# A fourth score bank for the grouped attention, with one shared bank for the dense tiles beside it

**Profiler page.** The page is one execution under the profiler, slowest core; times in us unless marked ns, Lnnn a source line. Parts: engine busy times, 40 slices in busy tenths (PEclk is TensorE's granted clock), DMA queues, the critical chain, the costliest instruction groups (busy, mean ns, idle before and its releaser), DMA issues.

```text
span 2536.1 us, 43160 instructions
## 1 busy us (share of the span) xinstructions
PE 2406.8 (95%) x13984; PEld 1629.8 (64%) x13984; DVE 1754.9 (69%) x4221; ACT 1212.6 (48%) x3463; POOL 843.4 (33%) x1251
## 2 busy tenths in 40 slices
PE   5889999999999999987899999999999999999996
PEld 3556666666666666654666666566666666788885
DVE  5677888887787778879377877868787877312222
ACT  2355444544444544445356657675666656211111
POOL 2333344444444434432144444443333434000000
PEclk9899999999999999998999999999999998999998
DMA  9234221222232212222222122322212242701101
GB/s 346 95 109 110 101 75 68 93 76 101 84 109 84 101 63 73 80 92 79 100 97 101 51 81 93 117 68 80 101 41 91 70 172 81 278 34 71 38 17 38
DMA packets 101613, 238.34 MB, mean 94 GB/s; under 512 B 19688, under 2 KB 23784, under 8 KB 96784
## 3 DMA queue, kind: packets, MB, share of 16 engines
q1 hardware_dynamic: 101392, 235.60, 26.2%
HBM read 155.28 MB, written 80.30 MB: 93 GB/s over the span
## 4 chain that ended last, share of the span: by engine, by line
PE 71%; DVE 17%; issue 5%; DMA 3%; ACT 2%; POOL 1%; SPq 0%; DVEq 0%; ACTq 0%; POOLq 0%
PE bank L1655 32%; PE bank L233 13%; PE bank L249 8%; PE bank L272 8%; PE bank L665 5%; DVE lay_lut_w L648 4%; PE bank L237 3%; DVE lay_nmax L287 3%; DVE lay_pt L319 2%; DMA h_work<-lay_hh 2%; DVE lay_eq L631 1%; ACT lay_w L334 1%; PE bank L477 1%; PE bank L1704 1%; DVE lay_x L385 1%
## 5 line engine op out<-in xcount | busy, mean ns | idle before, releaser
L347 POOL TENSOR_SCALAR lay_w<-lay_w,lay_rs 128x128 f32<-128x128 f32 (+3 forms) x1024 | 680.9, 674 | 1235.5 <-DVE lay_rs L300 1235.2
L334 ACT ACTIVATE lay_w<-bank,lay_nmax 128x128 f32<-128x128 f32 (+3 forms) x1024 | 542.7, 530 | 802.2 <-DVE lay_nmax L287 782.4
L287 DVE TENSOR_REDUCE lay_nmax<-bank 128x1 f32<-128x128 f32 (+3 forms) x1024 | 493.2, 483 | 296.4 <-PE bank L237 292.5
L249 PE MATMUL bank<-all_ident,lay_w 128*128 128x128 f32 x2560 | 458.9, 279 | 24.1 <-DVE lay_pt L319 11.3
L648 DVE SCALAR_TENSOR_TENSOR lay_lut_w<-lay_eq,lay_lut,lay_lut_w 128x528 f32<-128x528 bf16 x480 | 406.7, 847 | 1.7
L249 PEld LDWEIGHTS bank<-all_ident,lay_w 128*128 128x128 f32 x2560 | 305.3, 143 | 76.5 <-issue 35.0
L317 ACT ACTIVATE lay_pt<-bank 128x128 f32<-128x128 f32 (+3 forms) x768 | 320.9, 418 | 64.9 <-PE bank L249 64.7
L233 PE MATMUL bank<-lay_kt,lay_qt 64*128 64x128 f32 (+3 forms) x1024 | 261.1, 491 | 22.9 <-ACT lay_w L334 21.8
L233 PE MATMUL bank<-lay_m_kt,lay_m_qt 32*128 32x256 f32 (+3 forms) x1024 | 252.0, 483 | 11.1 <-ACT lay_w L334 10.2
L1655 PE MATMUL bank<-lay_f_h,lay_f_w 128*128 128x512 f32 (+1 forms) x1056 | 256.0, 395 | 0.0
L1655 PEld LDWEIGHTS bank<-lay_f_h,lay_f_w 128*128 128x128 f32 (+1 forms) x1056 | 196.0, 187 | 43.6 <-issue 0.6
(11 more groups left out here) (157 smaller groups left out, 2998.0 us busy)
## 6 DMA issues: line engine op xcount, KB each, us to landing
h_work<-lay_hh SPq DMA_DIRECT2D x60, 512.0 KB, 3.0
lay_h<-h_work SPq DMA_DIRECT2D x15, 2048.0 KB, 8.0
x_work<-lay_x SPq DMA_DIRECT2D x24, 1024.0 KB, 4.7
lay_x<-x_work SPq DMA_DIRECT2D x24, 1024.0 KB, 5.9
w_work<-lay_lut_w SPq DMA_DIRECT2D x32, 528.0 KB, 3.1
lay_f_w<-w_work SPq DMA_DIRECT2D x11, 1536.0 KB, 11.8
lay_m_h<-h_work SPq DMA_DIRECT2D x8, 2048.0 KB, 8.0
lay_lut_w<-in_idx_dram SPq DMA_DIRECT2D x32, 264.0 KB, 2.8
```

What stands on the lines that cost most here:

```text
L249: mm = pe.transpose(self.bank[self.TURNED[u % len(self.TURNED)]][:, to * P:(to + 1) * P], self.w[:, u % self.WR, m * P:(m + 1) * P], self. ...
L287: dve.tensor_reduce(self.nmax[:, u % self.SMALL:u % self.SMALL + 1], self.scores(u)[:, 0:n * P], AX, ALU.max, negate=True).then_inc(self.s ...
L334: act.activation(self.w[:, u % self.WR, 0:n * P], self.scores(u)[:, 0:n * P], ACT.Exp, bias=self.nmax[:, k:k + 1], accum_out=self.sums[:, ...
L347: pool.tensor_scalar(w, w, self.rs[:, k:k + 1], 1.0, ALU.mult, ALU.mult).then_inc(self.s_norm, 1)
```

**Timings so far.**

| what | number |
|---|---|
| time, median of 3 | 2536.68 us |
| the profiled execution's own time | 2538.1 us |
| its span | 2536.1 us |
| TensorE (PE) busy | 2406.8 us, 95% |
| VectorE (DVE) busy | 1754.9 us, 69% |
| ScalarE (ACT) busy | 1212.6 us, 48% |
| GpSimd (POOL) busy | 843.4 us, 33% |
| mean granted clock of TensorE | 0.978 |
| ACT copy of a turned query tile, L1223, 128x512 | mean 599 ns |

**Reference program.**

```python
x = L0_attn_hidden_states                        # (4, 512, 512)
h = layernorm(x) * (1 + ca) + sa
x = x + ga * teacher(h, wq, wk, wv, wo)          # grouped attention: the stage of the change
h = layernorm(x) * (1 + cb) + sb
x = x + gb * ffn0(h, ...)                        # an attention of 16 heads
x = x + ga1 * attn1(mod(x), Wq, Wk, Wv, Wo)      # an attention of 16 heads
x = x + gb1 * swiglu(mod(x), lut, gate_idx, up_idx, down_idx)

def teacher(hs, wq, wk, wv, wo):
    q, k, v = heads(hs @ wq.T), heads(hs @ wk.T), heads(hs @ wv.T)
    q, k = rope(q), rope(k)                      # x * cos + rotate_half(x) * sin
    scores = causal(q @ k.T / sqrt(64))          # k, v repeated 4 times
    return (softmax(scores) @ v) @ wo.T
```

**Patch.** In the grouped stage the scores rotate through banks 0, 1, 2 and 7. All of `q`, `kv`, `o` and the query transposes now share bank 6 in one order; `kv` of the prologue (iteration -1) keeps bank 7. The key transposes and the norm's transposes go to the value bank, 5, between two groups of values. ScalarE copies `q` into `qn` and the keys and values into `kn` and `v`, at the end of its odd steps; RoPE on VectorE then works in place in SBUF, with one semaphore wait inside. The transposes and parts of the norm move to other steps.

```diff
-    SCORES = (0, 1, 2)
+    SCORES, MORE = (0, 1, 2), (0, 1, 2, 7)
+    def scores_free(self, pe, u):
+        if u < self.first:
+            if u >= len(self.MORE):
+                pe.wait_ge(self.s_exp, u - len(self.MORE) + 1)
+            elif u == len(self.MORE) - 1:
+                self.new_bank(pe)
+        else:
+            pe.wait_ge(self.s_exp, max(u - len(self.SCORES) + 1, self.first))
...
-    SIDE = {6: (("q", 0), ("q", 1), ("q", 2), ("n", 0), ("q", 3), ("n", 2), ("o", 0), ("o", 1), ("o", 2), ("o", 3)),
-            7: (("kv", 0), ("kv", 1), ("kv", 2), ("n", 1), ("kv", 3), ("n", 3)) + tuple(("t", n) for n in range(NT))}
-    O_AT, T_AT, N_AT = (18, 22, 26, 30), (18, 20, 22, 24, 26, 28), (11, 13, 15, 17)
+    SIDE = (("q", 0), ("kv", 0), ("q", 1), ("kv", 1), ("q", 2), ("kv", 2), ("q", 3), ("kv", 3),
+            ("t", 0), ("o", 0), ("t", 1), ("o", 1), ("t", 2), ("o", 2), ("t", 4), ("o", 3))
+    TURNS = (("q", 0), ("q", 1), ("q", 2), ("k", 0), ("q", 3), ("k", 1))
+    O_AT, T_AT, N_AT = (18, 22, 26, 30), (16, 20, 24, 26, 28, 28), (10, 12, 18, 20)
+    def side_of(it, kind, n):
+        if kind == "n" or kind == "t" and TURNS[n][0] == "k":
+            return bank[fl.VALUES]
+        return bank[7 if kind == "kv" and it == -1 else 6]
...
-    G_SHIFT_AT, G_SPLIT_AT = (12, 14, 16, 18), (13, 15, 17, 19)
+    G_SHIFT_AT, G_SPLIT_AT = (11, 13, 19, 21), (12, 14, 20, 22)
...
+            def take_q(it, t):                       # ScalarE
...
+                act.wait_ge(s_q, TT * i + t + 1)
+                act.activation(qn[:, t, :], side_of(it, "q", t)[:, :], ACT.Copy).then_inc(s_qe, 1)
+            def take_kv(it, t):
...
+                act.wait_ge(s_kv, n + 1)
+                act.activation(kn[:, t, :, 0, :], src[:, 0:KC].rearrange("p (g e) -> p g e", e=HD), ACT.Copy).then_inc(s_ke, 1)
+                act.activation(v[:, n % V_RING, :], src[:, KC:2 * KC], ACT.Copy).then_inc(s_ke, 1)
...
+                    t, z = divmod(gs, 4)             # after exp, turned tile and value bank of the step
+                    if t < TT and z == 1:
+                        take_q(gi, t)
+                    if t < TT and z == 3:
+                        take_kv(gi, t)
...
-            def rope(t, src, dst, c0, heads):        # VectorE
+            def rope(t, x4, c0, heads):
-                dve.tensor_tensor(dst, x4, cs[:, None, :].to_broadcast([P, heads, HD]), ALU.mult)
                 dve.tensor_tensor(r4[:, :, 0:HALF], x4[:, :, HALF:HD], ...)
-                return dve.tensor_tensor(r4[:, :, HALF:HD], x4[:, :, 0:HALF], ...)
+                dve.tensor_tensor(r4[:, :, HALF:HD], x4[:, :, 0:HALF], ...).then_inc(s_rot, 1)
+                roped[0] += 1
+                dve.wait_ge(s_rot, roped[0])
+                return dve.tensor_tensor(x4, x4, cs[:, None, :].to_broadcast([P, heads, HD]), ALU.mult)
...
-                        rope(t, bank[7][:, 0:KC], kn[:, t, :, 0, :], QC, GC)
-                        dve.tensor_copy(v[:, n % V_RING, :], bank[7][:, KC:2 * KC]).then_inc(s_rkv, 1)
+                        dve.wait_ge(s_ke, 2 * n + 1)
+                        rope(t, kn[:, t, :, 0, :], QC, GC).then_inc(s_rkv, 1)
...
             def gqa_free(it, kind, n):               # TensorE: the side bank's last reader
+                if kind == "t" and TURNS[n] == ("k", 0):
+                    if it >= 0:
+                        pe.wait_ge(fl.s_ot_lo, KT * it + 2)
+                    return
...
-                        pe.wait_ge(s_rq, TT * i + n + 1)
+                        pe.wait_ge(s_qe, TT * i + n + 1)
-                        pe.wait_ge(s_rkv, TT * i + n + 1)
+                        pe.wait_ge(s_ke, 2 * (TT * i + n + 1))
...
+                    if m == 0 and g % KT < 2 and nrm is not None:      # before a group of values
+                        pe.wait_ge(nrm.s_h, KT * q + 2 * (g % KT + 1))
+                    if m == 0 and g % KT == 2 and i + 1 < ITS:
+                        pe.wait_ge(s_qt, NT * (i + 2))
```

More of the change, by code:

```diff
@@ L116 @@
     PAIR = 5 * S
-    new_slot = None
+    new_slot = new_bank = None
     def __init__(self, c, bank, segments, gap, lag, pt, w, consts):
@@ L188, in scores @@
     def scores(self, u):
-        return self.bank[self.SCORES[u % len(self.SCORES)]]
+        banks = self.MORE if u < self.first else self.SCORES
+        return self.bank[banks[u % len(banks)]]
+    def scores_free(self, pe, u):
[6 more added lines that the diff above has]
+            pe.wait_ge(self.s_exp, max(u - len(self.SCORES) + 1, self.first))
     def by_act(self, u):
@@ L229, in pe_scores @@
             rows = slice(n_in * hd, (n_in + 1) * hd)
-            if v >= len(self.SCORES):
-                pe.wait_ge(self.s_exp, v - len(self.SCORES) + 1)
+            self.scores_free(pe, v)
             pe.matmul(self.scores(v)[:, 0:n * P], q(h)[rows, i * P:(i + 1) * P], k(h)[rows, k0 * P:(k0 + n) * P],
@@ L756, in build_layers @@
     s_x1 = at("s_x1", 142336, [P, TT, D])
-    s_x3 = at("s_x3", 103424, [P, TT, D])
+    s_tmp3 = at("s_tmp3", 105472, [P, 2, 4 * D])[:, :, 0:D]
+    s_x3 = at("s_x3", 103424, [P, TT, 2 * D])[:, :, 0:D]
     s_part = at("s_part", 158720, [P, 2, D])
@@ L790, in build_layers @@
     s_q, s_kv, s_rq, s_rkv = c.sem("q"), c.sem("kv"), c.sem("q_roped"), c.sem("kv_roped")
+    s_qe, s_ke, s_rot = c.sem("q_out"), c.sem("kv_out"), c.sem("rotated")
     s_qadd, s_kadd, s_tr, s_qt = c.sem("q_added"), c.sem("k_added"), c.sem("tr"), c.sem("qt_out")
@@ L803, in build_layers, with last_bank @@
     s_mh, s_pj, s_ev, s_vs = c.sem("m_h"), c.sem("pj"), c.sem("pj_out"), c.sem("vsum")
+    def last_bank(eng):
+        eng.wait_ge(s_ke, 2 * TT)
+    fl.new_bank = last_bank
     pieces = [(raw_q[:, k, :], wq[:, :, k, :]) for k in range(KT)]
@@ L809, in build_layers @@
     NPC = len(pieces)
-    SIDE = {6: (("q", 0), ("q", 1), ("q", 2), ("n", 0), ("q", 3), ("n", 2), ("o", 0), ("o", 1), ("o", 2), ("o", 3)),
-            7: (("kv", 0), ("kv", 1), ("kv", 2), ("n", 1), ("kv", 3), ("n", 3)) + tuple(("t", n) for n in range(NT))}
-    NQT = HC // 2
-    O_AT, T_AT, N_AT = (18, 22, 26, 30), (18, 20, 22, 24, 26, 28), (11, 13, 15, 17)
+    SIDE = (("q", 0), ("kv", 0), ("q", 1), ("kv", 1), ("q", 2), ("kv", 2), ("q", 3), ("kv", 3),
[6 more added lines that the diff above has]
+        return bank[7 if kind == "kv" and it == -1 else 6]
     def gqa_jobs():
@@ L928, in first_of @@
         first.x = first.xn = xs[q]
+        first.tmp = s_tmp3 if q == B - 1 else res.tmp
         first.hh = h[:, :, :, :].rearrange("p z k s -> p k z s") if q == 0 else hh
-        first.banks = bank[2:6] if q < 2 else [bank[6], bank[7]] * 2
+        first.banks = bank[2:6] if q < 2 else [bank[fl.VALUES]] * KT
         return q
@@ L943, in norm_of @@
         norm.xn, norm.tmp = (raw_q, raw_kv.rearrange("p (s k) n -> p s (k n)", s=2)) if q < B - 1 else (res.x, res.tmp)
-        norm.banks = [bank[6], bank[7]] * 2 if q < B - 2 else [bank[fl.VALUES]] * KT
+        norm.banks = [bank[fl.VALUES]] * KT
         if q == LAST_Q:
@@ L1218, in take_turn @@
                 act.wait_ge(s_tr, NT * i + n + 1)
-                src = bank[6 if ("t", n) in SIDE[6] else 7]
-                if n >= NQT:
-                    act.activation(kt[:, i % 2, n - NQT, :], src[:, :], ACT.Copy).then_inc(s_qt, 1)
-                else:
-                    act.activation(qt[:, i % 2, n, :], src[:, :], ACT.Copy, scale=HD ** -0.5).then_inc(s_qt, 1)
+                src = side_of(it, "t", n)
+                kind, m = TURNS[n]
+                if kind == "k":
+                    act.activation(kt[:, i % 2, m, :], src[:, :], ACT.Copy).then_inc(s_qt, 1)
+                else:
+                    act.activation(qt[:, i % 2, m, :], src[:, :], ACT.Copy, scale=HD ** -0.5).then_inc(s_qt, 1)
+            def take_q(it, t):
+                i = target(it, "q")
+                if i is None:
+                    return
+                if t == 0 and i >= 1:
+                    act.wait_ge(s_tr, NT * i)
+                act.wait_ge(s_q, TT * i + t + 1)
+                act.activation(qn[:, t, :], side_of(it, "q", t)[:, :], ACT.Copy).then_inc(s_qe, 1)
+            def take_kv(it, t):
+                i = target(it, "kv")
+                if i is None:
+                    return
+                n = TT * i + t
+                src = side_of(it, "kv", t)
+                act.wait_ge(s_kv, n + 1)
+                act.activation(kn[:, t, :, 0, :], src[:, 0:KC].rearrange("p (g e) -> p g e", e=HD), ACT.Copy).then_inc(s_ke, 1)
+                act.activation(v[:, n % V_RING, :], src[:, KC:2 * KC], ACT.Copy).then_inc(s_ke, 1)
             def take(it, j):
@@ L1323, in _ @@
                 if g is not None:
+                    if g == KT + 1:
+                        act.wait_ge(first.s_t, KT * B)
                     if g == ITS * KT:
@@ L1381, in split @@
                 dve.tensor_tensor(dst[:, 1], raw_w, dst[:, 0].bitcast(F32), ALU.subtract).then_inc(s_lo, 1)
-            def rope(t, src, dst, c0, heads):
```

(80 more changed lines are left out.)

**Outcome.** New time over old: 1.0665, so slower.

The changed kernel takes 2703.39 us (median of 4 runs, 2700.31 to 2713.65) against 2536.42 us before (2531.03 to 2537.17). The ratio is 1.0665, interval 1.0652 to 1.0678: 167 us or 6.65% slower.

The account below looks back on a forecast made before the run. The prediction took TensorE to bound the grouped stage, busy 196.5 of 200 us. It summed 2537 - 12 + 29 + 8 to about 2562 us, then forecast 2556 us because one sample carries the large term; range 2524 to 2582 us.

Parts of the forecast that it names:

- TensorE bounds the stage, so the change can win little: Grouped stage: TensorE, busy 196.5 of 200 us, keeps all its work, so only its waits can be won, 12 us at most.
- The bound on the gain: Grouped stage: 7.4 us of scores waiting for an exponential plus 4.8 us of norm transposes waiting for RoPE, 12 us at most.
- A query tile must wait for ScalarE's copy of keys and values: Bank 6 handover: copies behind the step's second exponential hold the query tile about 0.9 us, 32 times, 29 us.
- the foreseen place: Bank 6 steps with no values product between the two tiles, twice in each of 16 iterations, about 0.9 us each.
- The values product of step 29: Grouped stage: it must wait until the last key transpose is copied out, some 0.5 us in 15 iterations, 8 us allowed.
- The sum has two new waits: Grouped stage: only the query tile's wait, 29 us, and the values product's wait at step 29, 8 us, were added.
- Full granted clock throughout: Grouped stage: TensorE was described as busy 196.5 of 200 us at full granted clock; the sum has no clock term.
- ScalarE may reach its copies early: Grouped stage: with half its time idle, ScalarE usually copies early, only won waits remain, about 2525 us; faster by over 0.2%: 0.30.
- the way to the other side: Grouped stage: the case for a faster kernel, ScalarE early at its copies, about 2525 us; chance of over 0.2% faster 0.30.

**Why the prediction was wrong.**

The forecast was slower, 2556 us within 2524 to 2582, and it came out slower, but by 167 us where about 20 were forecast. The cause of the outcome is shown: the new handovers of PSUM banks and the early query transpose tie TensorE, which set the pace, to the lag of the engines that read its tiles. In the changed kernel's trace four new kinds of wait took 150 us of TensorE's time, and its matmuls took 23 us more at a lower clock. With bank 7 given back to the dense tiles, the first query transpose back at step 18 and the key transposes out of the value bank, all three together, the kernel took 2560 us, so 5.8 of the 6.65 points went.

- *TensorE bounds the stage, so the change can win little.* Right that TensorE bounds it: it ran 6373 matmuls there, where it was 6375. The bound on the gain was put at 12 us because the stage was taken to run from 110 to 1080 us. It runs from 78 to about 1210 us, as the score matmuls show, and over it the waits that could be won were 29.5 us (21.8 for exponentials, 7.7 for RoPE). They vanished from the trace, but most not through the fourth bank: with scores on three banks and all else changed, 7.7 us were left of the 21.8, and the ratio was 1.0664 against 1.0665.
- *A query tile must wait for ScalarE's copy of keys and values, 32 times 0.9 us, 29 us, and elsewhere the values product hides the copies.* Right in kind, and the total of 34.2 us in 44 waits looks right in size partly by luck. In the foreseen place there were 30 waits with 22.8 us. The other 14, with 11.4 us, came behind a values product that was to hide them: most of them were 0.73 us long.
- *The values product of step 29 (of the 32 steps of an iteration) waits for the last key copy, an allowance of 0.5 us, 8 us.* The wait was foreseen, but the allowance holds only beside the other waits: 12.0 us in 15 waits in the changed kernel. With bank 7 given back to the dense tiles it read 55.2 us in 15 waits, the largest of all, and moving the key transposes back to a side bank, which also let the last two query transposes go back to their steps 22 and 24, was worth 75 us (2635 to 2560).
- *The sum has two new waits, and all other handovers stand in it at nothing.* This is the step that failed: it looked at the handovers between `q` and `kv` and at the last key copy, and went through neither the rest of the shared bank's order nor the new step table. Three of the four query transposes now follow an output tile in bank 6, one step behind its last matmul. That tile's reader is VectorE's gate, which stands behind up to two lookup terms of 0.8 us: 58.6 us in 42 waits. The first query transpose moved from step 18 to 16, right behind step 15, to which GpSimd's last RoPE addition belongs: 45.1 us in 15 waits; with bank 7 given back, putting this transpose back to step 18 took 30 us off (2664 to 2635).
- *Full granted clock throughout.* Taken over from the kernel before without a word. In the changed kernel the clock fell to 0.50 within a wait of 2.02 us for the gate, and behind it eight matmuls took 3.25 us that took 1.73 us at full clock. Over the stage the granted clock was 0.94 where it was 0.98, and TensorE was busy 23 us longer for the same instructions.
- *ScalarE may reach its copies early, as half of its time is idle.* This was the way to the other side, and the 44 waits for its values copy refute it. ScalarE's share of idle time said nothing of when it is free. In the changed kernel it stood idle for 2.50 us before an exponential whose maximum VectorE had not taken, with the copies behind it in its queue, and the query tile started 0.86 us late. With bank 7 given back and the first query transpose at step 18, such a stand was 4.20 us, with the key copy behind it.

The sizes of the waits don't add up to the time that their removal brings. Taking away 93 us of waits (gate and values copy) brought 39 us, since 43 of them turned up at the key copies and 7 at GpSimd's addition. The edits were taken back in one order only, and in another order their shares would differ.

What is left, 0.85% with the three put back, was not fully taken apart. ScalarE's copies with RoPE in place cost 0.59% (interval 0.42 to 0.75) when put alone into the kernel before. The other 0.26% may be the norm's transposes in the value bank and their other steps, but the intervals of the two kernels overlap, so this is open. The handovers without the added copies were not run, so it is open too how much of their cost comes from the longer queues of ScalarE and VectorE. A version that keeps four score banks and mends the handovers was not tried.

**What to carry to other kernels.**

Where one engine sets the pace and the others only keep up, the slack between them is the number of steps between a tile's write and the next claim on its bank. So for each shared buffer write down its whole new order of users, the reader of each, what stands ahead of that reader in its engine's queue, and how many steps are left; a mean busy share of 50% does not answer this. And when one wait is removed, expect the next tie to the same late engine to grow: the size of a wait in a list is what the waits before it have left.

**What the runs showed of the hardware.**

- TensorE's granted clock fell within single waits of 2.0 and 3.4 us. In the changed kernel TensorE was busy for all of 3.67 us at 1.00, then idle for 2.03 us with a mean of 0.93, and behind this wait the clock was 0.50 (1.2 GHz) for 2.65 us and the next 3.25 us. With bank 7 given back and the first query transpose at step 18 its mean was 0.85 over an idle stretch of 3.36 us and 0.50 for the next 3.26 us. A shorter wait of 0.86 us did not bring it down: the eight matmuls 3 us later took 1.73 us. From 200 to 1000 us the mean was 0.95, and 1.00 again when the new waits were gone. "The default state is throttled, and activity releases the throttle", says the Trainium skill, "TensorE: Matmul & The Clock Gate", section "What's actually happening"; by that sentence such a wait costs a second time, in slower matmuls behind it, and the trace agrees with its 3.25 us for 1.73.
- VectorE's product of two fp32 operands was no faster out of SBUF than out of PSUM, and slower while GpSimd worked. The cosine product of 128x512, with its tile in PSUM, took 669 to 692 ns, 60 of the 64 times beside GpSimd. In place in SBUF, in the kernel before with ScalarE's copies, its median was 829 ns: the 16 of 64 beside which GpSimd had no instruction took 691 to 693 ns, the 47 that overlapped one by over 0.2 us took 741 to 884 ns. Of the 128x128 ones two ran without GpSimd and took 293 ns, against a median of 608 ns and up to 1270 ns. Two of the 128x512 ones in that trace, the first without GpSimd and the second beside it:

```profile
653.55 0.69 DVE L1421 TENSOR_TENSOR lay_qn<-lay_qn,lay_cos 128x512 f32<-128x512 f32 x1
...
662.24 0.88 DVE L1421 TENSOR_TENSOR lay_qn<-lay_qn,lay_cos 128x512 f32<-128x512 f32 x1
...
662.55 0.88 POOL L1183 TENSOR_TENSOR lay_kn<-lay_kn,lay_rn 128x128 f32<-128x128 f32 x1
```

The Trainium skill, "VectorE: DVE Perf Modes", section "Two Vector instructions with no wait between them", has the second of two SBUF inputs come through an interface that is shared with GpSimd. The traces agree: beside GpSimd the 128x512 product with both operands in SBUF took longer, the one with an operand in PSUM did not (669 to 682 ns).
